# A language-model block: the high part of the attention rows cast on ScalarE, V's projection ahead of the output projection

## The diff under test

The cast of the high part, `attn_r[:, 0]`, leaves VectorE and becomes an activation on ScalarE: for the first sequence of a pair between `exponents(b, 2)` and `exponents(b, 3)`, for the second one in the next body between `copy_turned(a, 0)` and `exponents(a, 2)`. TensorE does `project_v(i + 1)` ahead of `project_out(a)`. VectorE does `copy_turned(b, 1)` ahead of the low part of a.

```diff
@@ tensor, body
             if after:
                 pe.wait_ge(attn_normed, a + 1)
                 turn_a(i + 2)
+            if following:
+                project_v(i + 1)
             project_out(a)
-            if following:
-                project_v(i + 1)
@@ vector
         def split_attention(n):
-            dve.wait_ge(attn_normed, n + 1)
-            need(dve, out_done, n)
-            nc.vector.tensor_copy(attn_r[:, 0, :], attn[:]).then_inc(attn_hi, 1)
             dve.wait_ge(attn_hi, n + 1)
...
             norm_attention(a)
+            copy_turned(b, 1)
             split_attention(a)
-            copy_turned(b, 1)
@@ scalar
+        def high_attention(n):
+            act.wait_ge(attn_normed, n + 1)
+            need(act, out_done, n)
+            nc.scalar.activation(attn_r[:, 0, :], attn[:], ACT.Copy).then_inc(attn_hi, 1)
...
-        def body(i, following=True, after=True):
-            a, b = 2 * i, 2 * i + 1
+        def body(i, first=False, following=True, after=True):
+            a, b, before = 2 * i, 2 * i + 1, 2 * i - 1
             copy_turned(a, 0)
+            if not first:
+                high_attention(before)
             exponents(a, 2)
...
             copy_turned(b, 0)
             exponents(b, 2)
+            high_attention(a)
             exponents(b, 3)
...
-        body(0)
+        body(0, first=True)
...
+        high_attention(SEQS - 1)
```

More of the change, by code:

```diff
@@ L444, in body @@
                 turn_a(i + 2)
-            project_out(a)
             if following:
                 project_v(i + 1)
+            project_out(a)
             pe.wait_ge(turn_even_out, 2 * b + 1)
```

## The computation

```python
h = W[x] + 2.0 * (A[x] @ B)                      # 64 x 128 x 256, float32
n = layernorm(h)
q, k, v = heads(n @ Wq.T), heads(n @ Wk.T), heads(n @ Wv.T)   # 16 heads of 16
p = softmax(where(causal, -inf, q @ k.T / sqrt(16)))
h = h + (p @ v).reshape(64, 128, 256) @ Wo.T
h = h + experts(layernorm(h))                    # 16 routed experts, 4 chosen, and a shared one
```

## The kernel as it stood

| what | value |
|---|---|
| time, median of 3 runs | 1435.45 us (1433.26 to 1438.29) |
| the profiled execution: its time, its span | 1432.1 us, 1430.3 us |
| busy in the span: PE, VectorE, ScalarE | 95%, 77%, 66% |
| busy from 300 to 400 us: PE, VectorE, ScalarE | 97.54, 93.27, 88.95 us |
| granted TensorE clock from 300 to 400 us | 1.00 of full |
| projection of V, `L320`, one pair from 309.21 us | 12 matmuls in 1.58 us |
| cast of the high part, `L501`, on VectorE | 289 ns each |
| ScalarE's copy of turned probabilities, `L668`, waiting for `L346`, 100 to 600 us | 25.8 us in 25 waits |

### One profiled run, no edit

How to read it: one execution, slowest core, us unless ns; L and a number is a source line. 1 busy time by engine, 2 the same in 40 slices (tenths; PEclk the granted TensorE clock), 3 DMA queues, 4 the chain that set the end, 5 groups by cost and what they waited for, 6 DMA issues and landing times.

```text
span 1430.3 us, 37327 instructions
## 1 busy us (share of the span) xinstructions
PE 1354.5 (95%) x11076; PEld 1139.3 (80%) x11076; DVE 1094.4 (77%) x4760; ACT 945.9 (66%) x3316; POOL 596.3 (42%) x690
## 2 busy tenths in 40 slices
PE   4999999999999999998799999999889999999997
PEld 4888888888888888886688888878767887788786
DVE  4899999999999999997577777787655655566564
ACT  4898888889888889887455555545344454445453
POOL 4233223322333223320254544455466555565555
PEclk9999999999999999999799999999999999999999
DMA  1010001000010010000022222222346655566565
GB/s 58 23 26 25 15 26 26 26 14 26 26 26 18 22 26 26 22 22 2 9 91 87 72 87 83 72 78 92 119 97 103 104 99 99 100 103 100 97 101 76
DMA packets 66865, 83.11 MB, mean 58 GB/s; under 512 B 10192, under 2 KB 59760, under 8 KB 66544
## 3 DMA queue, kind: packets, MB, share of 16 engines
q0 software_dynamic: 32384, 47.29, 17.2%
q1 hardware_dynamic: 34288, 33.43, 8.1%
HBM read 33.94 MB, written 46.74 MB: 56 GB/s over the span
## 4 chain that ended last, share of the span: by engine, by line
PE 42%; DMA 4%; DVE 3%; issue 1%; ACT 1%; POOL 1%; POOLq 0%; ACTq 0%; DVEq 0%
PE gate_ps L1140 10%; PE out_ps L1164 6%; PE gate_ps L1080 6%; PE up_ps L1080 6%; PE out_ps L1092 6%; DMA out<-silu,xs 4%; PE misc_ps L1046 2%; PE up_ps L1153 2%; PE misc_ps L1039 1%; PE misc_ps L1126 1%; PE aux_ps L1126 1%; PE aux_ps L1062 1%; DVE xT L1417 0%; PE aux_ps L1053 0%; ACT silu L1546 0%
## 5 line engine op out<-in xcount | busy, mean ns | idle before, releaser
L661 ACT ACTIVATE probs<-probs,neg_max 128x128 f32<-128x128 f32 x1024 | 396.5, 391 | 24.0 <-DVE recip L484 17.1
L977 POOL DMA_INDIRECT out<-silu,xs x140 | 217.9, 1556 | 151.6 <-ACT silu L1546 143.5
L476 DVE CUSTOM_DVE_ANT_0 probs<-scores_ps,mask 128x128 f32<-128x128 f32 x1024 | 228.3, 281 | 11.9 <-issue 11.0
L1140 PE MATMUL gate_ps<-ffn_hi,xT 128*128 x560 | 211.5, 418 | 3.4 <-DVE xT L1417 3.4
L661 ACT ACTIVATION_READ_ACCUMULATOR probs<-probs,neg_max 128x1 f32 x1024 | 194.6, 190 | 0.0
L230 POOL TENSOR_TENSOR rstd<-var_eps,minus_half 128x2 f32<-128x2 f32 x32 | 23.2, 725 | 386.5 <-DVE var_eps L533 386.5
L346 PE MATMUL turn_ps<-ident,probs 128*128 128x128 f32 x1024 | 149.0, 278 | 6.5 <-ACT probs L661 3.8
L943 POOL DMA_INDIRECT expert_rows<-rows,slot_int x128 | 127.1, 993 | 39.5 <-issue 30.3
L1423 DVE TENSOR_TENSOR hid<-gate_ps,silu 128x256 f32<-128x256 f32 x140 | 59.3, 424 | 103.5 <-ACT silu L1536 103.4
L1536 ACT ACTIVATE silu<-gate_ps 128x256 f32<-128x256 f32 x140 | 53.8, 384 | 123.7 <-PE gate_ps L1140 123.6
L346 PEld LDWEIGHTS turn_ps<-ident,probs 128*128 128x128 f32 x1024 | 113.1, 141 | 27.0 <-issue 26.5
(11 more groups left out here) (196 smaller groups left out, 3604.2 us busy)
## 6 DMA issues: line engine op xcount, KB each, us to landing
xs<-expert_rows SPq DMA_DIRECT2D x140, 132.0 KB, 2.6
out<-h SPq DMA_DIRECT2D x16, 512.0 KB, 3.1
piece<-in_ffn_w SPq DMA_DIRECT2D x32, 144.0 KB
out<-silu,xs POOLq DMA_INDIRECT x140, 3.9
expert_rows<-rows,slot_int POOLq DMA_INDIRECT x128, 2.5
probs<-in_attn_w SPq DMA_DIRECT2D x1, 1024.0 KB, 5.4
a_rows<-in_lora_a,idx_pair POOLq DMA_INDIRECT x64
emb_rows<-in_emb,idx_pair POOLq DMA_INDIRECT x64, 2.8
```

The costliest lines, as they stand in the source:

```text
L476: last = nc.vector.tensor_tensor_reduce(probs[:, 4 * g + j, :], scores_ps[g][:, j * P:(j + 1) * P], mask[:], 1.0, NEVER, ALU.add, ALU.min, ...
L661: last = nc.scalar.activation(probs[:, j, :], probs[:, j, :], ACT.Exp, bias=neg_max[:, j:j + 1], scale=-1.0, accum_out=sums[:, j:j + 1])
L977: nc.gpsimd.indirect_dma_start(out=out_d, out_offset=at, in_=silu[:, t % 2, D:2 * D], in_offset=None, compute_op=ALU.add).then_inc(result_ ...
L1140: mm = nc.tensor.matmul(gate_ps[t % 2][:].rearrange("p (w n) -> p w n", w=2), xT[:, 0, a, k, at:at + P], both_w[b][:, :, k, bass.ds(column ...
```

## Expected

TensorE was taken to bound the attention block. 0.6 + 0.4 - 0.1 = 0.9 us a pair at most, 27 us over some 30 pairs, was cut to about 0.7, or 21 us, giving 1456 us, range 1436 to 1468.

## Timing with the edit

Change in run time: +2.3%.

| | before | after |
|---|---|---|
| time, median | 1434.36 us (4 runs, 1432.36 to 1438.29) | 1467.32 us (4 runs, 1466.91 to 1470.15) |
| ratio | | 1.023, 95% interval 1.0209 to 1.0251 |
| span of the profiled execution | 1430.3 us | 1465.4 us |
| an undisturbed pair in the attention block | 20.22 us | 21.07 us |
| first TensorE instruction of the expert block starts at | 686.29 us | 717.90 us |

The changed kernel is slower by 2.3%. Of the 35.1 us between the two spans, 31.6 us have been lost when the expert block starts (717.90 - 686.29); the rest, 3.5 us, lies in that block, whose program is the same. A pair is measured from one start to the next of ScalarE's copy of the LoRA rows into `a_T`; an undisturbed one is a pair with TensorE's clock at its full rate throughout, and nearly all of these are of equal length.

The account below looks back on a forecast made before the run.

Parts of the forecast that it names:

- TensorE sets the pace: Attention block: TensorE is busy 97.5 of 100 us, VectorE 93, ScalarE 89, so only what TensorE waits for counts.
- The main cause, the chain behind the output projection: Second half of a pair: later output projection delays LoRA rows' copy, low part, add and reciprocals; about 0.6 us lost.
- The saved wait: TensorE's wait for the low part of the attention goes away: 9.0 us in 25 pairs, 0.36 us a pair.
- The second cause, the cast ahead of the copy of x: First half of a pair: ScalarE's cast delays the copy of x, costing TensorE up to 0.4 us at K's projection.
- 0.1 us given back: First half of a pair: the earlier low part of the attention gives back perhaps 0.1 us.
- part of it will be absorbed: Later TensorE shortens the other engines' waits, so 0.9 us a pair at most is taken as about 0.7, or 21 us.
- The way to a faster time: LoRA rows' copy fits beneath eight transposes, ScalarE's cast is hidden, only the 0.36 us wait changes: about 1424 us; faster 0.13.
- The rival, that the casts load ScalarE wherever they stand: Casts cost time by loading ScalarE, wherever placed; the order of the projections is harmless. Posed with the experiments, no chance given.

## Looking back

### Why the prediction was right, and where a size was off

**TensorE sets the pace: right.** A pair of sequences grew from 20.22 to 21.07 us where the clock was at its full rate, and that growth is in waits of TensorE: from 300 to 400 us, at full clock in both kernels, TensorE is busy 92.4 us instead of 97.5, VectorE 86.7 us instead of 93.3, and ScalarE 88.9 us as before, in spite of its casts.

**The main cause, the chain behind the output projection: right in place and size.** With V's projection first, the output projection ends 2.56 us after the turn of the LoRA rows starts, instead of 1.34 us. ScalarE's copy of these rows needs the end of that projection, since both lie in one PSUM bank and the kernel keeps them apart by a semaphore, and the copy (0.38 us), the low part (0.42 us), the add (0.41 us) and the reciprocals (0.24 us) follow one by one before TensorE may turn the reciprocals. Forecast were 0.6 us lost a pair, the saved wait counted in. The links that the forecast names give less, 0.46 us: the projection's end at 310.65, 0.36 us of copy and 0.99 us to the turn make 312.00 and not 312.1, against 311.54 before. The small gaps between the links, 0.09 us ahead of the copy and 0.03 us behind it in the trace after, make up for most of that. Measured is a wait of 0.65 us a pair there, and with the order of the projections alone changed, the kernel before took 1453.72 us (ratio 1.0167, 1.0123 to 1.0211), with a pair longer by 0.54 us. Splitting the LoRA rows ahead of the output projection in the changed kernel, both casts left on ScalarE, took the ratio to the kernel before from 1.023 (1.0209 to 1.0251) to 1.0145 (1.0103 to 1.0187), and the pair from 21.07 to 20.76 us.

**The saved wait: small, as the forecast had it in its sum.** The 0.36 us a pair that TensorE waited for the low part of the attention were waits of its weight loads; no wait of its matmuls stood there. With the order of the projections alone changed, half of them went, and the pair grew by 0.11 us less than the new wait of 0.65 us.

**The second cause, the cast ahead of the copy of x: right.** Forecast were 0.4 us at K's projection and 0.1 us given back. Its wait grew from 0.22 to 0.61 us a pair. With that cast alone moved to ScalarE, the kernel before took 1443.94 us (ratio 1.0094, 1.0057 to 1.0132), with a pair longer by 0.30 us.

In the Trainium skill, the page "ScalarE: Activation LUTs", section "What ACT_TABLE_LOAD costs", gives an activation with immediate scale and bias 186 ns + 0.833 ns an element, and an overlap of about 93 ns between neighbours; for 256 elements that is an estimate of 399 ns, or 306 ns in a row. The trace agrees: the cast shows 0.40 to 0.41 us, and the next exponents start 0.31 us after it does. The same cast took VectorE 289 ns, so it moved at an even price; what it cost was its place in the row.

**The sum: the step that was mis-sized is "part of it will be absorbed".** 0.6 + 0.4 - 0.1 = 0.9 us a pair were worked out, and then cut to 0.7, or 21 us, because a later TensorE would shorten the other engines' waits. Nothing was absorbed: the pair grew by 0.85 us, and the two causes measured one by one make 0.54 + 0.30 = 0.84 us. Nor did the other engines' waits get shorter in sum. ScalarE's for turned probabilities fell from 25.8 us in 500 to 2.6, but its wait for the reciprocals rose from 13.5 to 29.3; of the same 500 us ScalarE is busy 439.9 instead of 446.0, and VectorE 429.4 instead of 467.8.

**What the forecast left out: TensorE's clock.** Six pairs of the changed loop take 22.29 to 22.49 us, with a stretch of some 3.5 us at half the clock in each, 7.9 us in all; the kernel before has none from 40 to 670 us. They came with the order of the projections and its 0.65 us wait: that order alone brought five, also 7.9 us, the second sequence's cast alone brought none, and with the LoRA rows split early in the changed kernel they were gone. The expert block starts 31.6 us later than before; with the order of the projections alone changed it was 23.6 us, and with the second sequence's cast alone on ScalarE 10.5 us, together 34.1. Counted by pairs, 0.85 us in 29 of them are 24.7 us, and with the 7.9 us this is the 31.6 us, within 1 us (the start of the loop and two slightly longer pairs before make the difference). The last 3.5 us of the span lie in the expert block. Its program is the same in all eight traces of this case, and it takes from 742.5 to 748.5 us in them, so 3.5 us are within that spread; what makes the spread stays open.

**The number.** 1456 us were forecast, with 1436 to 1468 as the range, and 1467.32 us were measured. The 0.7 us by which this lies within the range are luck: nothing in the forecast stood for the 7.9 us of low clock or for the 3.5 us in the expert block.

**The way to a faster time fell.** It led to about 1424 us, and had the copy of the LoRA rows fit beneath the eight transposes. The copy does fit (304.24 to 304.62, beneath transposes to 305.02), but the three instructions of VectorE behind it don't.

**The rival, that the casts load ScalarE wherever they stand, fell too.** With the order of the projections changed and only the first sequence's cast on ScalarE, the pair is 20.76 us, the same as with no cast on ScalarE. (VectorE's copy of turned probabilities stood ahead of the low part there, as the change has it; that move was not tried by itself.) That the first cast is harmless holds only behind the longer chain: with the order of the projections undone in the changed kernel, TensorE waits 0.76 us a pair for the low part, and the kernel takes 1481.98 us (ratio 1.0321, 1.0285 to 1.0357). With the LoRA rows split early and the second cast back on VectorE, 0.23 us a pair are left, beside a wait of VectorE of 0.60 us a pair for the first sequence's cast; that these two belong together was read from the trace and not tried by a run of its own.

### What to carry to other kernels

When a step is put later on the engine that sets the pace, follow what waits for its end, through every tile of its memory bank, to the next point where that engine waits: the price is the length of that chain less the work that lies beside it. An engine with spare time in the sum can still hold up the pace by an instruction put ahead of one that others wait for, here 0.3 us ahead of a copy with 0.18 us of slack. And where a chain worked out link by link ends on an engine that is busy 97 of 100 us, don't cut the sum for slack on the others unless a row shows where it comes back: here the cut took 0.2 us a pair off a sum that was right.

### What the runs showed of the hardware that was not expected

TensorE's clock fell for some 3.5 us at a time in a loop that keeps it over 90% busy, and the mean busy share doesn't tell which kernels suffer. With the order of the projections alone changed, a pair takes 20.76 us, PE is busy 94.3 us from 300 to 400 us, and five pairs have such a stretch; with the LoRA rows split early in the changed kernel, a pair also takes 20.76 us, PE is busy 94.1 us in the same window, and none has. What differs in the trace is where TensorE stands. The three kernels with a wait of 0.65 us before the turn of the reciprocals have the stretches (the changed one, the one with the order of the projections alone changed, and the changed one with the second cast back on VectorE), and so has the changed one with the order undone, with 0.76 us before the output projection. The kernel before, the two with the LoRA rows split early (0.29 us before the reciprocals), and the one with the second cast alone on ScalarE, whose only long wait is the 0.63 us at K's projection, in the first half of a pair, have none from 43 to 670 us. In all sixteen stretches of the first three kernels in that time the fall came 2.4 to 2.9 us after the end of such a wait; in the seven of the fourth it came 0.1 to 0.4 us after its 0.76 us. But the waits stand in every pair, and a fall came in only five to seven of some 29 pairs. That one brings the other is read from these eight traces; no run isolates it.

In the Trainium skill, the page "TensorE: Matmul & The Clock Gate", section "What's actually happening", says that the clock gate follows how busy the engine has been recently, and that it gives either 1.2 or 2.4 GHz. The trace agrees on the levels: in one stretch of 2 us inside a slow part of the changed kernel (136 to 138 us) the granted clock was 0.50 of full, and from 140 us on it was 1.00 again. What recent work made it fall there, no run here shows.
